# Moving a linear attention stage into the slots of softmax attention and first experts, with the experts' weights streamed per slot

## Chip, cores and metric

The kernel runs on one core of a Trainium2 chip. The metric is the device time in microseconds of one execution. Times before are three executions on the chip; one further execution was recorded by the profiler.

## What is computed

An audio tower with a tokeniser and two layers. The batch is 16 sequences of 250 frames, the width 192. Each block adds its result to `h`; each reads the layer norm of `h`.

```
h = tok(x)                                    # DFT, mel, log, DCT, projection to 192
h = h + softmax_attention(layernorm(h))       # "A": 12 heads, top 100 of 250 kept
h = h + experts0(layernorm(h))                # "B": 8 experts, width 192, top 2, gate*sigmoid
h = h + linear_attention(layernorm(h))        # "C": relu features, 64 per head
h = h + experts1(layernorm(h))                # "D": 16 experts, top 8, gelu

# linear_attention, per sequence and head (d = 16, m = 64)
qp  = relu(q * d**-0.25 @ projection.T) + 1e-3
kp  = relu(k * d**-0.25 @ projection.T) + 1e-3
ctx = kp.T @ v
out = (qp @ ctx) / (qp @ kp.sum(0))
```

Everything is float32 except small masks.

## The kernel before

The five engines (PE for matmuls, DVE for vector work, ACT for activations, POOL, and SP as a DMA queue) each run a program written out by hand; they meet only by semaphores. There is no scheduler. A "batch" below is one of the 16 sequences of 250 frames, kept as two halves of 125 partitions.

**Stages.** First the tokeniser. Then a list of 243 *slots* (`slots()`, numbered T; `T // 12` is i, `T // 4 % 3` is g, `T % 4` is s). In every slot each engine does one piece of softmax attention (a unit is four heads of a batch; it passes through seven groups of four slots) and, from slot 47, one of the 12 pieces of the first experts of a batch (`m0_up`, `m0_first`, `m0_tanh`, `m0_act`, `m0_weigh`, `m0_hidden`, `m0_down`). So 12 slots carry one batch of both. New softmax units end at slot 192 and their last pieces near slot 215; the first experts end at slot 242. After the slots comes the linear attention as a stage of its own, a loop over the 16 batches (`c_body` on PE, ACT and DVE), and then the second experts (`moe`).

**The slot of each engine.** PE: `a_pt` (transposes of the kept weights, waits for DVE), `a_scores`, in one slot of four `a_qk`, `m0_up`, `a_pv`, `m0_down`. DVE: `a_steps` when s is 0, `m0_first` (adds bias and clamps gate and up, reading the PSUM bank that `m0_up` filled a slot earlier), `a_top` (top-k), `m0_act`, `m0_weigh`, `m0_hidden`, `a_keep`, and `a_start_and_rank` when s is 1. ACT: `a_exp`, `a_count` (eight passes over the scores), the copies out of PSUM (`a_pt`, `a_s`, `a_qk`), and `m0_tanh`.

**PSUM.** There are eight banks. `m0_up` writes bank 5 and bank 7 in turn, so it waits for the DVE reads of the slot before the last (`u_set` at 12b+s-1). Softmax attention has banks 0 to 4, the first experts' result is bank 6. The linear attention, being alone, used banks 0 to 7.

**First experts' weights.** `w_b_g`, `w_b_u` and `w_b_d` are loaded once, at the start, and stay in SBUF (1536, 1536 and 1152 KB). Per slot SP sends only the row of routing weights (`spread_rows`, ring of four).

**SBUF of the linear attention.** `qT`, `qp`, `kp` lie in `arena`, whose space softmax attention uses before for its scores; `v` shares `vaug` and the normed input shares `xT`.

## Time and profile before

| | us |
|---|---|
| three runs, median | 2680.43 |
| lowest and highest | 2673.62, 2687.41 |
| the profiled execution, own time | 2691.15 |
| its span, first to last instruction | 2689.1 |
| DVE add that ends slot 62 | 485.0 |
| DVE add of slot 194 | 1548.3 |
| last add of the slots, slot 242 | 1747.3 |
| first router matmul of the second experts | 2055.7 |

Busy shares over the span are PE 90%, DVE 68%, ACT 57%. They are averages over stages that have different limits, so the windows of each stage say more. A line number is that of the kernel before. [...]

### The profile page before, as it was taken

Reading aid. Unit: us, or ns where it says so; the run is one execution under the profiler, and the core shown is the slowest. Engines: PE = TensorE matmul, PEld = TensorE weight load, DVE = VectorE, ACT = ScalarE, POOL = GpSimd, SP = SyncE. Lnnn points to the kernel's source line nnn. Section 1 sums busy time; section 2 is a strip of 40 time slices with the busy share of each in tenths; the row PEclk is TensorE's granted clock in tenths of the full one; section 3 lists DMA queues with packets and bytes.
Section 4 is the critical chain, followed back from the end, with each engine's and each line's share of the span. In section 5 each row is a group of like instructions: output and inputs, shape, how many; then the busy total and the mean of one; then the engine's idle time right before and its main releaser. Section 6 shows DMA issues by size and latency. Waiting matters only on the chain.

```text
span 2689.1 us, 39761 instructions
## 1 busy us (share of the span) xinstructions
PE 2431.5 (90%) x11650; PEld 2052.7 (76%) x11650; DVE 1836.2 (68%) x6330; ACT 1527.3 (57%) x4856; POOL 72.7 (3%) x45
## 2 busy tenths in 40 slices
PE   7778789989998999999998977999997999999999
PEld 3446677777777787877777766878886999999898
DVE  3258899999999999999999998734442322222223
ACT  2398888888788878879888763211111222222222
POOL 0000000000000000000000000000000101110110
PEclk9975578888788878868877778999997999999999
DMA  3000000000010000000000000220000000000000
GB/s 124 0 1 1 1 17 18 14 21 16 13 21 18 18 16 17 17 16 19 19 13 20 16 20 16 47 83 0 0 0 1 4 7 3 6 6 6 3 6 10
DMA packets 34998, 44.09 MB, mean 16 GB/s; under 512 B 6054, under 2 KB 33676, under 8 KB 34060
## 3 DMA queue, kind: packets, MB, share of 16 engines
q1 hardware_dynamic: 32208, 38.57, 5.6%
q10 hardware_dynamic: 2592, 3.33, 0.4%
q8 instruction: 69, 1.13, 0.2%
q14 instruction: 129, 1.06, 0.1%
HBM read 38.43 MB, written 3.20 MB: 15 GB/s over the span
## 4 chain that ended last, share of the span: by engine, by line
PE 44%; DVE 34%; ACT 9%; issue 8%; POOL 2%; DVEq 1%; DMA 1%; another core or an unknown queue 0%; SPq 0%; ACTq 0%; POOLq 0%
PE bank L465 20%; PE bank L714 7%; ACT late L927 5%; DVE late L1362 4%; DVE late L1359 3%; DVE late L1385 3%; PE bank L544 3%; DVE late L1355 3%; DVE late L1247 2%; DVE late L1469 2%; DVE late L1365 2%; DVE extra L1496 2%; PE bank L579 2%; POOL arena L447 2%; PE bank L775 2%
## 5 line engine op out<-in xcount | busy, mean ns | idle before, releaser
L927 ACT ACTIVATE late<-arena,late 125x250 bf16<-125x250 f32 x1152 | 561.5, 494 | 0.0
L1562 DVE TENSOR_TENSOR pair<-pair,arena 128x500 f32<-128x500 f32 x192 | 138.9, 724 | 444.9 <-PE bank L714 354.4
L465 PE MATMUL bank<-xT,late 128*128 128x250 f32 x1536 | 360.8, 377 | 0.0
L579 PEld LDWEIGHTS bank<-vaug,late 125*125 125x125 f32 x1536 | 241.3, 231 | 153.5 <-ACT late L937 139.3
L579 PE MATMUL bank<-vaug,late 125*125 125x17 f32 x1536 | 233.7, 288 | 106.3 <-ACT late L937 105.4
L1041 ACT ACTIVATE pair<-bank 128x500 f32<-128x500 f32 x192 | 112.7, 587 | 382.0 <-PE bank L465 381.9
L544 PE MATMUL bank<-late 16*125 16x251 f32 x768 | 295.8, 519 | 20.6 <-ACT arena L904 19.7
L465 PEld LDWEIGHTS bank<-xT,late 128*128 128x128 f32 x1536 | 286.9, 192 | 26.3
L714 PE MATMUL bank<-late,pair 128*125 128x192 f32 x1536 | 280.4, 326 | 0.0
L714 PEld LDWEIGHTS bank<-late,pair 128*125 128x125 f32 x1536 | 258.3, 187 | 9.2
L465 PE MATMUL bank<-extra,w_b_g 128*128 128x250 f32 x768 | 261.9, 474 | 2.4 <-DVE late L1469 2.4
L465 PE MATMUL bank<-extra,w_b_u 128*128 128x250 f32 x768 | 241.3, 446 | 0.0
L544 PEld LDWEIGHTS bank<-late 16*125 16x125 f32 x768 | 168.3, 242 | 77.8 <-issue 29.8
L927 ACT ACTIVATION_READ_ACCUMULATOR late<-arena,late 125x1 f32 x1152 | 221.5, 192 | 0.0
L945 ACT ACTIVATE late<-arena,late 125x250 f32<-125x250 f32 x384 | 171.2, 496 | 76.9 <-DVE late L1385 76.8
L465 PEld LDWEIGHTS bank<-extra,w_b_g 128*128 128x128 f32 x768 | 168.2, 237 | 60.9 <-issue 34.6
L465 PEld LDWEIGHTS bank<-extra,w_b_u 128*128 128x128 f32 x768 | 181.4, 236 | 31.3
L565 PE MATMUL bank<-w_ident,late 125*125 125x125 f32 x768 | 153.8, 335 | 52.6 <-DVE late L1385 52.5
L927 ACT ACTIVATE pair<-arena,late 125x250 bf16<-125x250 f32 x384 | 187.6, 492 | 15.9 <-DVE late L1233 15.7
L642 PE MATMUL bank<-w_b_d,extra 128*125 128x192 f32 x768 | 192.4, 379 | 0.8 <-DVE extra L1496 0.8
L565 PEld LDWEIGHTS bank<-w_ident,late 125*125 125x125 f32 x768 | 139.2, 240 | 62.8 <-DVE late L1385 62.4
L1385 DVE SCALAR_TENSOR_TENSOR late<-arena,late 125x250 f32<-125x250 f32 x384 | 165.8, 473 | 13.4 <-DVE badi L1298 8.9
(182 smaller groups left out, 3867.6 us busy)
## 6 DMA issues: line engine op xcount, KB each, us to landing
late<-comb_rows SPq DMA_DIRECT2D x128, 125.0 KB, 2.9
late<-comb_rows SPq DMA_DIRECT2D x128, 62.5 KB, 2.6
late<-in_d SPq DMA_DIRECT2D x1, 3072.0 KB, 10.2
out_h<-extra ACTq DMA_DIRECT2D x16, 187.5 KB
late<-in_d SPq DMA_DIRECT2D x1, 2304.0 KB, 15.2
arena<-in_frames SPq DMA_DIRECT2D x1, 1562.5 KB
w_b_g<-in_b_g SPq DMA_DIRECT2D x1, 1536.0 KB
w_b_u<-in_b_u SPq DMA_DIRECT2D x1, 1536.0 KB
```

The lines of the kernel that those rows point to most:

```text
L465: ins = pe.matmul(dst, lhs(t), rhs(t), start=t == 0, stop=t == 1)
L544: ins = pe.matmul(bank[2][0:P, half * (N + 1):(half + 1) * (N + 1)], qk[r:r + DH, qk_slot(u), 0, half * P:half * P + P], qk[r:r + DH, qk_s ...
L565: ins = pe.transpose(bank[3][0:P, kh * N + half * P:kh * N + half * P + P], p_sb[:, s % 2, half, kh * P:kh * P + P], ident[0:P, 0:P])
L579: ins = pe.matmul(bank[4][0:P, at:at + VW], pT[:, s % 2, kh, half * P:half * P + P], vaug[:, p, kh, UH * g + s, :], start=kh == 0, stop=kh ...
L642: ins = pe.matmul(D[0:P, half * C:(half + 1) * C], hid0[:, s % 2, half * P:half * P + P], w["b_d"][:, s, :], start=False, stop=s == 11, sk ...
L714: ins = pe.matmul(D[0:P, half * C:(half + 1) * C], hid[:, s % 2, i, half * P:half * P + P], w["d_2"][:, 2 * s + i, :], start=(s == 0 and i ...
L927: ins = sc.activation(mk[:, n_par(u), t, :] if k == 3 else junk[:, t, :], s_sb[:, ub, t, 0:N], ACT.Sign, bias=thr[:, (n_par(u) + k + 1) % ...
L945: ins = sc.activation(e_sb[:, s % 2, half, :], s_sb[:, ub, t, 0:N], ACT.Exp, bias=nmx[:, ub, t:t + 1], scale=float(DH) ** -0.5)
L1041: sc.activation(gl[:, s % 2, :, :].rearrange("p i n -> p (i n)"), bank[1 + s % 3][:, 0:2 * N], ACT.Gelu_apprx_tanh).then_inc(gelu_set, 1)
L1362: top.mark(dv.match_replace(work[:, t, :], m16[:, t, 0:8], work[:, t, :], -BIG))
L1385: ins = dv.scalar_tensor_tensor(p_sb[:, s % 2, half, :], s_sb[:, ub, t, 0:N], kth[:, t:t + 1], e_sb[:, s % 2, half, :], ALU.is_ge, ALU.mult)
L1562: dv.tensor_tensor(hid[:, s % 2, :, :], gl[:, s % 2, :, :], c, ALU.mult).then_inc(hid_set[1], 1)
```

## The change

The linear attention leaves its own stage and becomes 12 steps per batch inside the slots. For batch b the steps are at slots 12b+65 (`c_normalise`), +66 (transpose), +67 and +68 (`c_qk`), +69 to +74 (`c_feature` 0 to 5), +75 (`c_ctx`), +76 (`c_out`), +77 (transpose of the output), +78 (projection), +79 (add to `h`). The list grows from 243 to 260 slots: slots 216 to 242 hold first experts and linear attention, 243 to 259 linear attention alone. All its PSUM steps but `v` and the transposed input use bank 7, which `m0_up` gives up: `m0_up` now has bank 5 alone and waits for DVE's `m0_first` of the slot it runs in (`u_set` at 12b+s, was one less). `qT`, `qp`, `kp`, `xTc` and `vc` get SBUF of their own. To make room the weights of the first experts are no longer resident: SP fetches 128 + 128 KB for `m0_up` (ring of 3) and 96 KB for `m0_down` (ring of 4) in every slot.

```diff
+CN_AT = END_AT + 3
+CX_AT = CN_AT + 1
+CQ_AT = CX_AT + 1
+CF_AT = CQ_AT + 2
+CC_AT = CF_AT + 6
...
+SLOTS = 12 * (B - 1) + CEND_AT + 1
+GUS, DNS = 3, 4
...
+            def load_up(n):
+                ge(sp, up_ps[0], n + 1 - GUS)
+                s = n % 12
+                for i, name in enumerate(("b_g", "b_u")):
+                    sp.dma_start(wgu[:, n % GUS, i, :, :],
+                                 d[name][:, :, 128 * s:128 * s + 128]).then_inc(wgu_set[n % GUS], 16)
+            def load_down(n):
+                ge(sp, down_ps[0], n + 1 - DNS)
+                sp.dma_start(wdn[:, n % DNS, :], d["b_d"][:, n % 12, :]).then_inc(wdn_set[n % DNS], 16)
...
             def m0_up(b, s):
-                ge(pe, u_set, 12 * b + s - 1)
-                ge(pe, gate_set, 12 * b + s - 1)
-                for i, name in enumerate(("b_g", "b_u")):
-                    ins = two_k(bank[5 + 2 * (s % 2)][:, i * N:(i + 1) * N],
+                n = 12 * b + s
+                pe.wait_ge(wgu_set[n % GUS], 32 * (n // GUS + 1))
+                ge(pe, u_set, n)
+                for i in (0, 1):
+                    ins = two_k(bank[5][:, i * N:(i + 1) * N],
...
+            def c_feature(b, u):
+                if u == 0:
+                    pe.wait_ge(cq_set, 4 * b + 4)
+                else:
+                    pe.wait_ge(f_set, 6 * b + u)
+                F = bank[7]
...
+                step = m0_at(T, CQ_AT)
+                if step:
+                    b, t = step
+                    if t < 2:
+                        c_qk(b, t)
+                    elif t < 8:
+                        c_feature(b, t - 2)
+                    elif t == 8:
+                        c_ctx(b)
+                    elif t == 9:
+                        c_out(b)
...
-            batches(pe, c_body)
...
+            def c_std(b):
+                sc.wait_ge(stat_set[2], b + 1)
...
+                step = m0_at(T, CF_AT + 1)
+                if step:
+                    b, t = step
+                    if t < 6:
+                        c_feature(b, t)
+                    elif t == 6:
+                        c_context(b)
+                    elif t == 7:
+                        divide(1, b, bank[7], co_ps, b + 1)
+                b = at_slot(T, CEND_AT)
+                if b is not None:
+                    add_to_h(3, b, bank[7], proj_ps[1], b + 1, h_set["C"])
```

PE in slot 68 of the steady part, before, from `a_scores` on (names in brackets are the semaphores that the row waits for; `late` holds softmax buffers, `extra` the experts' input and hidden values):

```order
L544 MATMUL bank2<-late 125x251 [waits s_set,qk_set]
L544 MATMUL bank2<-late 125x251
L465 MATMUL bank7<-extra,w_b_g 128x250 [waits gate_set,u_set]
L465 MATMUL bank7<-extra,w_b_g 128x250
L465 MATMUL bank7<-extra,w_b_u 128x250 x2
L579 MATMUL bank4<-vaug,late 125x17 [waits pt_set]
L579 MATMUL bank4<-vaug,late 125x17 x3
L465 MATMUL bank0<-w_a_v,xT 125x192 [waits xt_set0,dl_set0]
L465 MATMUL bank0<-w_a_v,xT 125x192 x3
L642 MATMUL bank6<-w_b_d,extra 125x192 [waits hid_set0]
L642 MATMUL bank6<-w_b_d,extra 125x192
```

The same slot after:

```order
L582 MATMUL bank2<-late 125x251 [waits s_set,qk_set]
L582 MATMUL bank2<-late 125x251
L503 MATMUL bank5<-extra,wgu 128x250 [waits u_set,wgu_set0]
L503 MATMUL bank5<-extra,wgu 128x250 x3
L617 MATMUL bank4<-vaug,late 125x17 [waits pt_set]
L617 MATMUL bank4<-vaug,late 125x17 x3
L503 MATMUL bank0<-w_a_v,xT 125x192 [waits xt_set0,dl_set0]
L503 MATMUL bank0<-w_a_v,xT 125x192 x3
L680 MATMUL bank6<-wdn,extra 125x192 [waits hid_set0,wdn_set2]
L680 MATMUL bank6<-wdn,extra 125x192
L503 MATMUL bank7<-xTc,w_c_qk 128x250 [waits cq_set]
L503 MATMUL bank7<-xTc,w_c_qk 128x250 x3
```

`m0_up` stays at its place in the slot but always has bank 5, and four matmuls of the linear attention stand at the slot's end.

DVE at the start of slot 71, before, where `m0_first` is followed by the top-k:

```order
L1466 TENSOR_SCALAR late<-bank7,w_b_bg 128x250 [waits tanh_set,gc_set,up_ps0]
L1469 TENSOR_SCALAR late<-bank7,bup1 128x250 [waits hid_set0]
L77 ISA [waits top_step]
L1359 MAX late<-late 125x8 x2
L1362 MATCH_REPLACE late<-late 125x250 [waits top_step] x2
```

The same after:

```order
L1549 TENSOR_SCALAR late<-bank5,w_b_bg 128x250 [waits tanh_set,gc_set,up_ps0]
L1552 TENSOR_SCALAR late<-bank5,bup1 128x250 [waits hid_set0]
L1530 TENSOR_SCALAR qp<-bank7 128x500 [waits f_ps]
L77 ISA [waits top_step]
L1402 MAX late<-late 125x8 x2
L1405 MATCH_REPLACE late<-late 125x250 [waits top_step] x2
```

A feature step now stands between `m0_first` and the top-k, and waits for what PE did last in the slot before.

The DMA queue SP, after, two slots of a batch (before, only the `comb_rows` rows stood there):

```order
L440 DMA late<-comb_rows 64x250 [waits gc_set]
L440 DMA late<-comb_rows 64x250
L416 DMA wgu<-in_b_g 128x2x128 [waits up_ps0]
L416 DMA wgu<-in_b_u 128x2x128
L422 DMA wdn<-in_b_d 128x192 [waits down_ps0]
L440 DMA late<-comb_rows 64x250 [waits gc_set]
L440 DMA late<-comb_rows 64x250
L416 DMA wgu<-in_b_g 128x2x128 [waits up_ps0]
```

Each routing row now queues behind three weight transfers that wait for PE.

## Rows read from the trace of the kernel before

**Rows 1.** The page: busy time by engine, and the granted clock in 40 slices.
```profile
PE 2431.5 (90%) x11650; PEld 2052.7 (76%) x11650; DVE 1836.2 (68%) x6330; ACT 1527.3 (57%) x4856; POOL 72.7 (3%) x45
PEclk9975578888788878868877778999997999999999
```

**Rows 2.** Windows: stretch, length, busy (records) by engine, PEclk, DMA share, GB/s.
```profile
485.02:579.50 94.48, 87.14 (x416) 71.34 (x414) 91.61 (x336) 80.00 (x276) 0.00 (x0) 0.84 0.08 18
485.02:1548.34 1063.32, 979.21 (x4458) 809.50 (x4457) 1021.84 (x3718) 876.61 (x3005) 0.00 (x0) 0.80 0.08 17
1548.34:1692.87 144.53, 110.69 (x574) 98.89 (x573) 130.57 (x462) 66.51 (x193) 0.00 (x0) 0.83 0.10 22
1692.87:1747.25 54.38, 52.10 (x272) 46.91 (x270) 44.28 (x136) 13.00 (x29) 0.00 (x0) 1.00 0.19 43
1747.25:2055.66 308.41, 291.06 (x1733) 249.23 (x1733) 129.32 (x329) 55.04 (x165) 0.00 (x0) 0.97 0.05 18
```

**Rows 3.** Timeline of DVE: adds to h that bound those windows (start, length).
```profile
485.02 0.55 DVE L1157 TENSOR_TENSOR h<-h,bank 125x384 f32<-125x384 f32 x1
...
1548.34 0.55 DVE L1157 TENSOR_TENSOR h<-h,bank 125x384 f32<-125x384 f32 x1
...
1747.25 0.55 DVE L1157 TENSOR_TENSOR h<-h,bank 125x384 f32<-125x384 f32 x1 [1.01 <-PE bank L642]
```

**Rows 4.** DVE in the linear attention (groups by form), then an add, then a norm.
```profile
L1599 DVE TENSOR_SCALAR arena<-bank 128x500 f32<-128x500 f32 x48 | 32.6, 679 | 19.7 <-PE bank L775 19.2
L1599 DVE TENSOR_SCALAR arena<-bank 125x512 f32<-125x512 f32 x32 | 22.1, 692 | 15.2 <-PE bank L785 14.8
L1399 DVE TENSOR_TENSOR o_sb<-bank,rsum 125x384 f32<-125x384 f32 x16 | 8.9, 557 | 0.6
L1624 DVE COPY cbd<-bank 64x102 f32<-64x102 f32 x32 | 8.4, 262 | 60.9 <-PE bank L795 60.7
L1397 DVE RECIPROCAL rsum<-bank 125x24 f32<-125x24 f32 x16 | 4.9, 308 | 53.7 <-PE bank L807 53.7
...
1722.17 0.55 DVE L1157 TENSOR_TENSOR h<-h,bank 125x384 f32<-125x384 f32 x1 [1.14 <-PE bank L642]
...
1723.58 0.44 DVE L1466 TENSOR_SCALAR late<-bank,w_b_bg 128x250 f32<-128x250 f32 x1
...
1696.20 0.67 DVE L1455 TENSOR_SCALAR extra<-h,mv,rstd 125x192 f32<-125x192 f32 x2
```

**Rows 5.** PE: projections of the linear attention; windows at full, half and mixed clock.
```profile
L465 PE MATMUL bank<-w_c_p,oT x128: 324/326/681, 1784.5 to 2049.8; 128*125 128x192 f32 x128
...
1800.00:1850.00 50.00, 48.95 (x307) 42.81 (x306) 20.21 (x54) 9.46 (x28) 0.00 (x0) 1.00 0.00 1
...
990.00:1020.00 30.00, 30.00 (x94) 25.15 (x94) 25.50 (x103) 19.64 (x70) 0.00 (x0) 0.50 0.04 10
...
150.00:300.00 150.00, 118.86 (x397) 91.02 (x396) 118.77 (x438) 134.31 (x484) 0.00 (x0) 0.58 0.00 1
```

**Rows 6.** Timelines: PE's up matmuls of a slot with s = 0; DVE's `m0_first`, twice.
```profile
1104.00 1.11 PE L465 MATMUL bank<-extra,w_b_g 128*128 128x250 f32 x4
...
1107.08 0.47 DVE L1469 TENSOR_SCALAR late<-bank,bup 128x250 f32<-128x250 f32 x1
...
1014.87 0.48 DVE L1466 TENSOR_SCALAR late<-bank,w_b_bg 128x250 f32<-128x250 f32 x1 [2.32 <-PE bank L465]
```

**Rows 7.** Timeline of PE in the linear attention: query/key, query features, context.
```profile
1767.61 3.65 PE L465 MATMUL bank<-xT,w_c_qk 128*128 128x250 f32 x16 [0.72 <-ACT xT L871]
...
1759.96 2.99 PE L775 MATMUL bank<-arena,w_c_bd 128*128 128x250 f32 x12 [0.40 <-ACT arena L1065]
...
1771.09 2.76 PE L795 MATMUL bank<-vaug,arena 125*128 125x34 f32 x24
```

**Rows 8.** DMA: routing rows (KB, us to landing); window of the second experts' weights.
```profile
late<-comb_rows SPq DMA_DIRECT2D x128, 125.0 KB, 2.9
...
1755.00:1760.00 5.00, 4.60 (x19) 3.76 (x17) 0.00 (x0) 1.64 (x6) 0.00 (x0) 0.74 0.96 413
```

More of the change, by code:

```diff
@@ L221, in build @@
         st6 = sb("st6", [P, 2, 6])
-        sums = [sb(f"sums{i}", [P, 2, 6]) for i in range(2)]
+        sums = [sb(f"sums{i}", [P, 2, 6]) for i in range(3)]
         mvb = sb("mvb", [P, 2, 2])
@@ L357, in build @@
         bc_set = sem("bc_set")
+        wgu_set = [sem(f"wgu_set{i}") for i in range(GUS)]
+        wdn_set = [sem(f"wdn_set{i}") for i in range(DNS)]
         ring_set = [sem(f"ring_set{i}") for i in range(RING)]
@@ new lines, in c_ctx @@
+            def c_ctx(b):
+                pe.wait_ge(f_set, 6 * b + 6)
+                pe.wait_ge(cv_set, b + 1)
+                for t in range(HEADS // 2):
+                    for half in (0, 1):
+                        ins = pe.matmul(bank[7][:, t * 2 * VW:(t + 1) * 2 * VW],
+                                        kp[:, half, 128 * t:128 * t + 128],
+                                        vc[:, half, 2 * t:2 * t + 2, :],
+                                        start=half == 0, stop=half == 1)
+                ins.then_inc(ctx_ps, 1)
@@ L647, in _, with c_out @@
+            def c_out(b):
+                pe.wait_ge(ctx_set, b + 1)
+                for half in (0, 1):
+                    for t in range(HEADS // 2):
+                        at = (half * HEADS + 2 * t) * VW
+                        ins = pe.matmul(bank[7][0:P, at:at + 2 * VW],
+                                        qp[:, t, half * P:half * P + P], cbd[:, t, :],
+                                        start=True, stop=True)
+                ins.then_inc(co_ps, 1)
             x_transpose(0, 0, 0)
@@ L801, in c_out @@
-            def c_out(b, p):
-                pe.wait_ge(ctx_set, b + 1)
-                ge(pe, o_set[1], b)
-                for half in (0, 1):
-                    for t in range(HEADS // 2):
-                        at = (half * HEADS + 2 * t) * VW
-                        ins = pe.matmul(bank[6][0:P, at:at + 2 * VW],
-                                        qp[:, t, half * P:half * P + P], cbd[:, t, :],
-                                        start=True, stop=True)
-                ins.then_inc(co_ps, 1)
@@ L981, in b_std, with c_x_copy, c_qk, c_v @@
                               bias=c_ln[0:P, :]).then_inc(std_set[1], 1)
+            def c_std(b):
+                sc.wait_ge(stat_set[2], b + 1)
+                sc.activation(std[:, 2 * b:2 * b + 2, :], mv[2][:, 2 * b:2 * b + 2, 1:2], ACT.Sqrt,
+                              bias=c_ln[0:P, :]).then_inc(std_set[2], 1)
+            def c_x_copy(b):
+                sc.wait_ge(xt_ps[2], b + 1)
+                ge(sc, cq_ps, 2 * b)
+                ge(sc, cv_ps, b)
+                sc.copy(xTc[:, 0, :], bank[0][:, 0:N])
+                sc.copy(xTc[:, 1, :], bank[0][:, N:2 * N]).then_inc(xt_set[2], 1)
+            def c_qk(b, i):
+                sc.wait_ge(cq_ps, 2 * b + i + 1)
+                ge(sc, f_ps, 6 * b)
+                for tile in (0, 1):
+                    sc.activation(qT[:, i, tile, :], bank[7][:, tile * N:(tile + 1) * N], ACT.Identity,
+                                  bias=bhalf[:, (0, 1, 2, 7)[2 * i + tile]:(1, 2, 3, 8)[2 * i + tile]],
+                                  scale=float(DH) ** -0.25).then_inc(cq_set, 1)
+            def c_v(b):
+                sc.wait_ge(cv_ps, b + 1)
+                ge(sc, ctx_ps, b)
+                for half in (0, 1):
+                    ins = sc.copy(vc[:, half, :, 0:DH],
+                                  bank[1][0:P, half * C:(half + 1) * C].rearrange("p (a d) -> p a d", a=HEADS))
+                ins.then_inc(cv_set, 1)
             def m0_tanh(b, s):
@@ L997, in _ @@
                     o_copy(0, i - 3, bank[0])
+                b = at_slot(T, CX_AT + 1)
+                if b is not None:
+                    c_x_copy(b)
+                step = m0_at(T, CQ_AT + 1)
+                if step and step[1] < 2:
+                    c_qk(*step)
+                b = at_slot(T, CQ_AT + 1)
+                if b is not None:
+                    c_v(b)
+                b = at_slot(T, CP_AT)
+                if b is not None:
+                    o_copy(1, b, bank[7])
                 if s and unit(i, g, p, 4 - s):
@@ L1013, in _ @@
                     b_std(b)
+                b = at_slot(T, END_AT + 1)
+                if b is not None:
+                    c_std(b)
                 b = at_slot(T, X_AT)
@@ L1548, in _ @@
                     normalise(0, i + 1, 1 - p)
+                b = at_slot(T, CN_AT)
+                if b is not None:
+                    c_normalise(b)
                 b = at_slot(T, LG_AT + 2)
```

288 lines of the change are left out of this document (122 added, 166 removed).

## The prediction

> **What bounds the kernel now.** Start with the page. PE is busy 90% of the span and the granted clock is low in the first half [rows 1]. That is an average over stages, so read the windows next. In the 11 batches of slots 62 to 194 one batch takes 1063.3/11 = 96.7 us, with DVE busy 96% and PE 92% at a mean clock of 0.80 [rows 2, 3]. The shortest batch takes 94.5 us, of which DVE is busy 91.6, the rest being gaps between its dependent instructions [rows 2]. So 94.5 us is what DVE alone needs, and waits for others add 2.2 us. In slots 218 to 242 PE binds: busy 52.1 of 54.4 us at clock 1.00 [rows 2]. The linear attention stage is bound by PE too: 308.4 us from the last add of the slots to the second experts, PE busy 291, DVE 129 [rows 2, 3]. Its idle DVE is what the change can fill; but DVE in the slots is not idle, so only a part of the 308 us is gained.
>
> **What the stage gives back.** The 308.4 us from slot 242's add to the first router matmul go, except two things. From the last projection (start 2049.8 [rows 5]) to 2055.7 are 6 us of closing add, norm and transpose that stay. And slots 243 to 259 are new: linear attention of the last batch, a chain in one bank. Its length, an estimate from rows: norm, square root, transposes and copies 4.5; query/key matmuls 3.65 and two ACT copies 5.3; six features in turn, each 2.99/3 of PE, 0.68 of DVE and 0.5 for two handovers, 13; context 2.76 + 0.54 + 0.6, the output matmuls alike with 0.87 of divide, 8.1; transpose, copy, projection 3.3; and 6.5 of waiting until the batch before it has left bank 7 [rows 4, 7]. That is 41. Saved: 308.4 - 6 - 41 = 261 us. The second experts' weights are fetched after slot 242 too. They move at 413 GB/s [rows 8], so their 10752 floats per partition, 5376 KB, need 13 us and hide behind the 41.
>
> **What DVE gets in the slots.** Per batch: three features at 0.68 and three at 0.69, of which back-to-back instructions overlap 0.09, so 3.6; context copies 0.54; reciprocal and divide 0.9; the add with statistics 1723.58 - 1722.17 = 1.4; reciprocal and norm 0.8 [rows 4]. Sum 7.2. The floor of a batch rises from 94.5 to 101.7 us. All of it is on the path. ACT gets some 4 us of copies at 82% busy (877 of 1063) [rows 2]: 84% of 102, no bound. Its extra square root stands beside the one it has, in the same slot.
>
> **What PE gets.** In its own stage a batch took (2049.8 - 1784.5)/15 = 17.7 us of PE at full clock, and 1733/16 = 108 records [rows 2, 5]. In the slots a batch has 4458/11 = 405 records. PE does 307 records in 50 us at full clock and 94 in 30 us when saturated at half clock, 6.14 and 3.13 per us [rows 5]. So 513 records need 84 us at full clock, 93 at a mean of 0.90 (a fifth of the time at half), 104 at 0.80, 164 at 0.50. Before, 405 needed 82 at 0.80. PE thus comes near DVE's 101.7. Which clock will it get? Less loaded stretches have less: 2.6 records per us go with 0.58, 4.2 with 0.80, 5.0 with 1.00 [rows 2, 5]. At 107 us a batch would have 4.8 per us, by these rows about 0.95; I take 0.90.
>
> **What the handshake adds.** `m0_up` now waits for DVE's `m0_first` of the same slot. When s is 0, `a_steps` stands before `m0_first`: PE began its up matmuls at 1104.0, and DVE's second read ended at 1107.6 [rows 6]. That is 3.5 us of new PE idle, three times a batch, 10.5, if PE is not late anyway. Behind the wait are queued `a_pv`, `m0_down`, the linear step, and next slot's `a_pt` and `a_scores`, for which ACT and DVE wait. Conversely DVE's feature step waits for PE's last work of the slot before, where earlier only the middle of that slot was needed; already before, DVE stood 2.3 us for the up matmuls in a half-clock stretch [rows 6], in which it was busy only 25.5 of 30 us [rows 5]. The price lies between 0 above the new floor (PE always ahead) and PE's 104 + 10.5 = 114.5 (clock as before, every stall paid). With 93 + 10.5 = 103.5 of PE time against 101.7 of DVE time, locked slot by slot, I take 5.3 us above the floor: 107 us per batch, where 405 records against 94.5 cost 2.2. It lies nearer the floor since at 0.90 PE is not over it by much.
>
> **The weight stream.** 352 KB per slot in three transfers, beside one routing row. A 125 KB row lands in 2.9 us, and the DMA engines are busy 8% at 17 GB/s [rows 2, 8]. 352 KB per 8.9 us are 40 GB/s more; at the same cost per byte, 19% busy, at twice that for shorter packets 38%. The up weights are asked for about two slots, 17 us, before use. The cover is gone only where slots are near 3 us; in slots 218 to 242, 3.7 us each after the change, I price it at 0 and at most 1 us per slot. The upper bound of 24 us is in the range. [...]
>
> **The sum**, on the profiled execution's 2691.2 us:
> - linear attention stage: -261
> - slots 67 to 194, 127/12 = 10.6 batches at +10.3: +109
> - slots 194 to 218, where DVE is busy 131 of 144.5 and PE 111 [rows 2]: two batches of C, 7.2 of DVE in the first, 12 of PE in the second: +20
> - slots 218 to 242, PE-bound at full clock: 2 x 17.7 = +35
> - start, slots 0 to 66, second experts: 0 (the resident weights were loaded behind the tokeniser)
>
> Total -97: 2594 us. The profiled execution lies 0.4% above the median of the runs, 2680.4; on that scale 2584 us.
>
> **Rivals.**
> 1. *DVE's floor and nothing more.* PE, almost without idle time, is granted the full clock and stays ahead: 84 us of matmul in a batch of 102.7. For it: clock 1.00 wherever PE works without pause [rows 2, 5]. Against: the handshake itself makes pauses. -261 + 64 + 15 + 35 = -147: 2534 us. [...]
> 2. *The clock stays at 0.80 and half of the stalls are paid.* A batch takes 112: -261 + 162 + 25 + 38 = -36: 2645 us. For it: DVE lost time in the half-clock stretch.
> 3. *Slower than before.* Each s = 0 wait drops the clock, PE works through the rest at half clock, and all of DVE's feature steps wait for it. Price: batch over 116, since (261 - 55)/10.6 = 19.4 us per batch eat the gain. With 10.5 of stall, PE must do 513 records in 105.7 us, 4.85 per us, which is a mean clock below 0.79: only a little under that of now. At a batch of 120 it is 2731 us, 2720 scaled. For it: 0.58 at 150 to 300 us. Against: the denser the records, the higher the clock.
> 4. *The change doesn't do what it says*: the stream of weights stalls every `m0_up`, and slots take some us more. The two slots of lead speak against it; it would add to rival 2 or 3.
>
> **Chances.** Forecast (batch 105 to 110, 2560 to 2620) 0.50; rival 1, 0.15; rival 2, 0.19; rival 3, 0.12; rival 4, 0.04. The range 2540 to 2660 takes in the forecast, the upper part of rival 1 and most of rival 2. About 0.5% is what a measurement can tell from no change. Faster by more than that (under 2667): forecast, rival 1, most of rival 2, 0.83. Within it 0.04. Slower 0.13.
>
> **What would show it.** Adds to `h` 107 us apart in the steady part (102 to 103: rival 1; 112 and more: 2 or 3). Mean clock there 0.90. PE waits on DVE's second `m0_first` instruction, longest where s is 0. No wait of PE on weight transfers. About 90 us for slots 218 to 242, some 45 from slot 242's add to the router. The prediction is wrong if ACT, held by the copies that now stand before its counting, becomes what DVE waits for, or if the DMA waits are not small.

## The result: slower, and where the time went

| | us |
|---|---|
| kernel after, median of 4 | 2710.06 |
| kernel before beside it, median of 4 | 2682.15 |
| ratio, with its 95% interval | 1.0118 [1.0074, 1.0163] |
| the profiled execution of after, own time | 2707.71 |
| its span | 2705.7 |

The change makes the kernel 1.2% slower. The prediction, 2584 us with a range of 2540 to 2660, was wrong in its sign; the outcome is that of its third rival. Of all runs in this document one, of the kernel with DVE's reads later (2630.3 us), was in the chip's slower state and is left out of its median. The page of after (the kernel after the change), busy time and PEclk (the granted clock in tenths of full speed), as in [rows 1]:

```profile
PE 2400.3 (89%) x11650; PEld 2046.7 (76%) x11650; DVE 1830.1 (68%) x6297; ACT 1532.9 (57%) x4873; POOL 73.1 (3%) x46
PEclk9755578889788787988899887778996999999999
```

PE leaves the same 11650 records in about the same busy time (2400.3 against 2431.5 us), so the page does not show where the time went. The windows do (columns as in [rows 2]). Their bounds are DVE's adds to `h` of slots 62, 74, 194, 218 and 242 and the first router matmul of the second experts:

```profile
481.02:582.77 101.75, 91.58 (x459) 76.88 (x458) 95.81 (x344) 85.08 (x293) 0.00 (x0) 0.87 0.24 59
582.77:1734.47 1151.70, 1027.49 (x5131) 871.72 (x5130) 1005.20 (x3562) 833.95 (x2839) 0.00 (x0) 0.85 0.21 52
1734.47:1917.25 182.78, 155.13 (x801) 138.54 (x802) 145.66 (x498) 72.60 (x212) 0.00 (x0) 0.84 0.25 65
1917.25:2011.55 94.30, 90.46 (x493) 79.63 (x491) 59.00 (x172) 21.56 (x52) 0.00 (x0) 0.98 0.40 100
2011.55:2074.40 62.85, 46.74 (x178) 36.33 (x178) 14.19 (x38) 5.39 (x17) 0.00 (x0) 0.63 0.22 88
```

Against [rows 2], stage by stage:

| stretch | before | after | measured | predicted |
|---|---|---|---|---|
| slots 62 to 194 | 1063.3 | 1253.5 | +190.1 | +109 |
| slots 194 to 218 | 144.5 | 182.8 | +38.3 | +20 |
| slots 218 to 242 | 54.4 | 94.3 | +39.9 | +35 |
| slot 242 to the router | 308.4 | 62.9 | -245.6 | -261 |
| start, and second experts | | | -6.1 | 0 |
| sum | | | +16.6 | -97 |

These are two single executions, 16.6 us apart; the medians are 27.9 us apart (before's profiled execution lies 9 us above its median).

The stage gave back 246 of the expected 261 us. The steady slots took most of it: the ten batches of slots 74 to 194 take 115.2 us each, not 107. PE's waits in these ten batches (what PE was about to do, who released it; total, times, longest):

```profile
PE bank L503 <- DVE late L1552: 106.4, 53, 6.7
PE bank L617 <- ACT late L981: 17.8, 30, 1.9
```

L503 here is `m0_up`'s first matmul, L1552 the second instruction of DVE's `m0_first`, L617 is `a_pv`. By slot, the waits for `m0_first` are 47.7 us where s is 0 (24 of 30 slots) and 58.4 us where s is 2 (27 of 30); the other slots have 0.3. Now add: PE is busy 1027.5 us, and waits 106.4 + 17.8. That is 1151.7, the whole window, so PE is idle for no other reason, and a batch is PE's busy time (102.7 us) plus its two waits (12.4). Such a sum does not by itself say that PE binds: it closes for before too (892.1 busy and 76.9 waiting in 968.8 us, in the first experiment below), where DVE was busy 96%. What it says is where the 18.3 us went that a batch grew by: 13.5 to PE's busy time, 4.7 to its waits. DVE, which bound the kernel before, is now busy only 1005 of 1152 us. It waits for PE 110 us in these ten batches, where before it waited 6. The longest are:

```profile
DVE h L1200 <- PE bank L503: 33.5, 10, 4.9
DVE kp L1530 <- PE bank L729: 32.9, 15, 3.2
DVE rsum L1441 <- PE bank L749: 27.4, 10, 6.0
```

These three are the linear attention's add (PE side: its projection), its feature step and its reciprocal (PE side: its output matmuls). Two neighbouring slots in the timelines of PE and DVE show how one wait makes the next; the last two rows are windows of the first slot and of the next:

```profile
1419.23 2.75 PE L503 MATMUL bank<-extra,wgu 128*128 128x250 f32 x8 [3.00 <-DVE late L1552]
1421.78 1.70 PE L617 MATMUL bank<-vaug,late 125*125 125x17 f32 x8
1424.19 1.49 PE L680 MATMUL bank<-wdn,extra 128*125 128x192 f32 x4
1425.47 2.23 PE L503 MATMUL bank<-w_c_p,oT 128*125 128x192 f32 x8
```
```profile
1418.62 0.47 DVE L1552 TENSOR_SCALAR late<-bank,bup 128x250 f32<-128x250 f32 x1
1423.66 0.47 DVE L1552 TENSOR_SCALAR late<-bank,bup 128x250 f32<-128x250 f32 x1
1427.73 0.55 DVE L1200 TENSOR_TENSOR h<-h,bank 125x384 f32<-125x384 f32 x1 [3.60 <-PE bank L503]
```
```profile
1419.23:1427.70 8.47, 8.47 (x34) 8.05 (x35) 4.87 (x14) 6.11 (x23) 0.00 (x0) 0.60 0.06 17
1429.22:1435.05 5.83, 5.83 (x38) 5.48 (x37) 5.36 (x24) 2.76 (x8) 0.00 (x0) 1.00 0.18 48
```

DVE's routing of the experts stood ahead of `m0_first`, which ended at 1419.1. PE had been idle 3.00 us for it. After that it took 2.75 us for the slot's four up matmuls, eight records in the trace (1.96 in the next slot), and 1.49 for the four records of the down projection's two (0.82 in the next slot), at a mean granted clock of 0.60 (1.00 in the next slot), and came to the projection at 1425.5. DVE came to the add at 1424.1 and was idle 3.60 us for the projection. Each engine has now waited for the other inside one slot.

### The profile page after: what moved, and what is told of

It is laid out like the page before. It is cut to its first block, busy times and chain, and to the rows that moved or that the text cites. A ratio compares the mean times of both kernels' runs of the same rounds, so it can differ in the third digit from the quotient of the medians.

```text
span 2705.7 us, 40334 instructions
## 1 busy us (share of the span) xinstructions
PE 2400.3 (89%) x11650; PEld 2046.7 (76%) x11650; DVE 1830.1 (68%) x6297; ACT 1532.9 (57%) x4873; POOL 73.1 (3%) x46
## 4 chain that ended last, share of the span: by engine, by line
PE 48%; DVE 32%; issue 9%; ACT 8%; POOL 2%; DVEq 1%; DMA 1%; another core or an unknown queue 0%; SPq 0%; ACTq 0%; POOLq 0%
PE bank L503 22%; PE bank L847 7%; ACT late L971 4%; DVE late L1428 4%; PE bank L617 4%; PE bank L680 3%; DVE late L1405 3%; DVE late L1290 3%; DVE late L1402 2%; PE bank L582 2%; DVE late L1408 2%; PE bank L749 2%; POOL arena L485 2%; DVE late L1552 2%; PE bank L729 1%
## 5 line engine op out<-in xcount | busy, mean ns | idle before, releaser
L503 PE MATMUL bank<-extra,wgu 128*128 128x250 f32 x1536 | 442.4, 439 | 149.9 <-DVE late L1552 149.9
L503 PEld LDWEIGHTS bank<-extra,wgu 128*128 128x128 f32 x1536 | 326.7, 221 | 234.4 <-issue 190.8
L503 PE MATMUL bank<-xT,late 128*128 128x250 f32 x1536 | 360.6, 377 | 0.0
L1133 ACT ACTIVATE pair<-bank 128x500 f32<-128x500 f32 x192 | 112.7, 587 | 382.7 <-PE bank L503 382.5
L617 PEld LDWEIGHTS bank<-vaug,late 125*125 125x125 f32 x1536 | 245.0, 233 | 103.9 <-ACT late L981 89.0
L503 PEld LDWEIGHTS bank<-xT,late 128*128 128x128 f32 x1536 | 286.6, 192 | 26.1
L617 PE MATMUL bank<-vaug,late 125*125 125x17 f32 x1536 | 234.2, 288 | 62.2 <-ACT late L981 62.2
L582 PE MATMUL bank<-late 16*125 16x251 f32 x768 | 263.3, 470 | 21.4 <-ACT arena L948 20.5
L582 PEld LDWEIGHTS bank<-late 16*125 16x125 f32 x768 | 151.7, 219 | 71.9 <-issue 27.4
L981 ACT COPY late<-bank 125x500 f32<-125x500 f32 x192 | 108.9, 567 | 153.1 <-PE bank L603 153.0
L680 PE MATMUL bank<-wdn,extra 128*125 128x192 f32 x768 | 191.7, 378 | 0.0
L1428 DVE SCALAR_TENSOR_TENSOR late<-arena,late 125x250 f32<-125x250 f32 x384 | 166.1, 475 | 13.5 <-DVE badi L1341 8.9
L948 ACT COPY arena<-bank 125x502 f32<-125x502 f32 x192 | 110.5, 576 | 81.4 <-PE bank L582 80.5
L1405 DVE MATCH_REPLACE8 late<-late 125x250 f32<-125x250 f32 x384 | 151.8, 403 | 0.0
L603 PEld LDWEIGHTS bank<-w_ident,late 125*125 125x125 f32 x768 | 129.6, 222 | 27.9 <-issue 20.0
## 6 DMA issues: line engine op xcount, KB each, us to landing
late<-in_d SPq DMA_DIRECT2D x1, 2304.0 KB, 16.6
```

Of the source, the lines that this page charges most:

```text
L503: ins = pe.matmul(dst, lhs(t), rhs(t), start=t == 0, stop=t == 1)
L582: ins = pe.matmul(bank[2][0:P, half * (N + 1):(half + 1) * (N + 1)], qk[r:r + DH, qk_slot(u), 0, half * P:half * P + P], qk[r:r + DH, qk_s ...
L603: ins = pe.transpose(bank[3][0:P, kh * N + half * P:kh * N + half * P + P], p_sb[:, s % 2, half, kh * P:kh * P + P], ident[0:P, 0:P])
L617: ins = pe.matmul(bank[4][0:P, at:at + VW], pT[:, s % 2, kh, half * P:half * P + P], vaug[:, p, kh, UH * g + s, :], start=kh == 0, stop=kh ...
L680: ins = pe.matmul(D[0:P, half * C:(half + 1) * C], hid0[:, s % 2, half * P:half * P + P], wdn[:, n % DNS, :], start=False, stop=s == 11, s ...
L1133: sc.activation(gl[:, s % 2, :, :].rearrange("p i n -> p (i n)"), bank[1 + s % 3][:, 0:2 * N], ACT.Gelu_apprx_tanh).then_inc(gelu_set, 1)
```

## The experiments

All times are medians, beside medians of before between 2683 and 2686 us. "Batch" is the mean of the ten batches of slots 74 to 194. Windows and waits are of one profiled execution each.

**One bank without the linear attention.** The kernel before, with only the handshake of the change. The linear attention keeps its stage.

```diff
-                ge(pe, u_set, 12 * b + s - 1)
-                ge(pe, gate_set, 12 * b + s - 1)
+                ge(pe, u_set, 12 * b + s)
...
-                    ins = two_k(bank[5 + 2 * (s % 2)][:, i * N:(i + 1) * N],
+                    ins = two_k(bank[5][:, i * N:(i + 1) * N],
```

> The kernel before with only the one-bank handshake of the change: m0_up always writes bank 5 and waits for DVE's m0_first of the same slot; the weights stay resident and the linear attention keeps its own stage. If the handshake costs something by itself (theory), PE waits about 10 us per batch for m0_first, the mean clock of the slots falls below 0.80, and the kernel is 10 to 50 us slower than before (2682), since without the linear attention PE has some 14 us of slack per batch. If the handshake only hurts once PE is full (rival), the time is within 10 us of before. If it is the handshake alone that ate the gain, it would be 100 us or more slower.

Measured: 2749.8 us, 1.0231 [1.0194, 1.0268]. The window of the ten batches:

```profile
578.47:1596.44 1017.97, 905.31 (x4050) 755.71 (x4050) 932.47 (x3382) 799.37 (x2740) 0.00 (x0) 0.77 0.07 16
```

PE's wait for `m0_first` in it:

```profile
PE bank L465 <- DVE late L1468: 93.4, 39, 8.3
```

The same window of before:

```profile
579.50:1548.34 968.84, 892.06 (x4042) 738.16 (x4043) 930.23 (x3383) 796.61 (x2731) 0.00 (x0) 0.79 0.08 17
```

And all of PE's waits in it. They are for ACT's copies and DVE's kept weights; for `m0_first` there is hardly one:

```profile
PE bank L579 <- ACT late L937: 48.3, 36, 3.6
PE bank L565 <- DVE late L1385: 26.6, 19, 3.6
PE bank L465 <- DVE late L1469: 1.2, 1, 1.2
PE bank L579 <- DVE o_sb L1399: 0.8, 1, 0.8
```

So the handshake alone costs 66 us, more than the 10 to 50 expected, and 4.9 us in each batch, although the work is the same and DVE's busy time too (932 and 930 us). Of the 4.9, 3.6 are more idle time of PE (112.7 against 76.8 us) and 1.3 more busy time, at 0.77 instead of 0.79.

**The weight stream alone.** The kernel before, with rings of 3 and 4 and the three transfers per slot; `m0_up` keeps its two banks, and no other part of the change is in.

```diff
+                    if n + 2 < 12 * B:
+                        load_up(n + 2)
+                    if n + 1 < 12 * B:
+                        load_down(n + 1)
```

> The kernel before with only the weight stream: two PSUM banks for m0_up, the linear attention in its own stage, but the first experts' weights fetched per slot. Theory: no PE instruction waits for a weight transfer, the time is within 5 us of before. Rival (the stream disturbs engines or delays the routing rows): 20 us or more slower, with batches above 98 us.

Measured: 2696.8 us, 1.0051 [1.0035, 1.0068]. Windows of slots 62 to 194 and 194 to 242, the last 24 of these by themselves, then a wait of PE:

```profile
478.81:1544.55 1065.74, 977.88 (x4457) 809.69 (x4455) 1022.51 (x3717) 875.57 (x3005) 0.00 (x0) 0.80 0.25 62
1544.55:1756.05 211.50, 169.43 (x840) 148.80 (x840) 175.36 (x597) 79.37 (x221) 0.00 (x0) 0.86 0.38 99
1689.85:1756.05 66.20, 58.40 (x274) 49.83 (x272) 44.68 (x136) 12.98 (x29) 0.00 (x0) 0.95 0.55 144
```
```profile
PE bank L492 <- DMA wgu<-in_b_u: 5.9, 6, 2.2
```

Slots 62 to 194 take 1065.7 us, 1063.3 before [rows 2]: next to nothing. The 13 us, between the two expectations, lie behind slot 194 (211.5 against 198.9), and 12 of them in slots 218 to 242: 66.2 against 54.4 us, or 2.8 us a slot where before had 2.3. The wait row is of 1690 to 1756 us; it accounts for about half.

**Two banks with the linear attention.** The kernel after, but `m0_up` alternates between banks 5 and 6 and waits for the slot before. To make bank 6 free, the down projection is written just ahead of `m0_up` into the bank that `m0_up` then overwrites. Its result is left out: DVE adds `h` to itself in its place. The matmuls are all there.

```diff
+                ge(pe, u_set, n - 1)
+                if n >= 3:
+                    m0_down(*divmod(n - 3, 12), bank[5 + n % 2])
                 pe.wait_ge(wgu_set[n % GUS], 32 * (n // GUS + 1))
-                ge(pe, u_set, n)
...
-                    ins = two_k(bank[5][:, i * N:(i + 1) * N],
+                    ins = two_k(bank[5 + n % 2][:, i * N:(i + 1) * N],
```

> The changed kernel with the double buffer of m0_up back and everything else in place. To free a bank, the down projection of the first experts is left out as a result: its matmuls are still issued, but directly in front of m0_up into the bank that m0_up then overwrites, and the add of their sum to h adds h to itself. m0_up alternates between banks 5 and 6 and waits only for m0_first of the slot before the last. Theory (the same-slot wait and what it does to the clock are what made a batch 115 us instead of 107): batches fall to 103 to 107 us, the clock of the slots rises above 0.88, the whole takes 2580 to 2630 us. Rival (PE has too much work at this clock in any case): batches stay at 112 or more and the time within 30 us of 2710.

Measured: 2571.0 us, 0.9588 [0.9568, 0.9607].

```profile
570.63:1629.81 1059.18, 965.43 (x5131) 816.97 (x5129) 1001.57 (x3562) 831.15 (x2839) 0.00 (x0) 0.90 0.22 57
```

The time is 9 us under the expected range. With the same 5131 records a batch takes 105.9 us. No PE wait on `m0_first` is left. (PE has a new one there, 42.4 us in ten batches, once a batch ahead of the first down matmuls at their earlier place; so what follows is if anything low.) So the handshake costs the changed kernel 139 us, twice what it costs the kernel before, and all else in it is worth -113 us. In a batch the handshake costs 9.3 us, of which only 3.0 are idle time of PE (124.2 against 93.8 us in ten batches); 6.2 are PE's busy time, 1027.5 against 965.4 us for the same records. The clock is 0.90, as the prediction had it for a kernel with the handshake.

**The read earlier.** The kernel after, with DVE's `m0_first` at the head of the slot, ahead of `a_steps`, the routing and the divide.

```diff
             for T, i, g, s, p in slots():
                 old, last = unit(i, g, p, 5), unit(i, g, p, 6)
+                was, new = m0_at(T, UP_AT + 2), m0_at(T, UP_AT + 1)
+                if new:
+                    m0_first(*new)
                 if s == 0:
...
-                was, new = m0_at(T, UP_AT + 2), m0_at(T, UP_AT + 1)
-                if new:
-                    m0_first(*new)
```

> The changed kernel with m0_first at the head of DVE's slot, ahead of a_keep 3, a_steps, the router, the divide and the adds, which it followed. Nothing is left out. Theory: PE's wait for it shrinks from 10.6 to 2 to 5 us per batch, batches come to 107 to 111 us, the whole to 2620 to 2680 us. Rival (the position in the slot does not matter, PE only waits elsewhere): within 15 us of 2710.

Measured: 2582.8 us, 0.9629 [0.9596, 0.9661]. The ten batches, and PE's wait in them:

```profile
579.69:1644.11 1064.42, 974.33 (x5127) 821.59 (x5125) 1000.53 (x3562) 831.12 (x2839) 0.00 (x0) 0.90 0.23 56
```
```profile
PE bank L503 <- DVE late L1552: 63.4, 37, 4.4
```

Three moved lines take 127 us off, nearly all that two banks give, and more than was expected. The waits for `m0_first` fall only from 10.6 to 6.3 us a batch, not to the 2 to 5 of the theory. Of the 8.7 us that a batch gains, 3.4 are idle time of PE and 5.3 its busy time (974.3 against 1027.5 us). This version computes all that the kernel computes and beats both kernels.

**The read earlier, elsewhere.** First only where s is 0, in front of `a_steps`, which was the one place that the prediction charged.

```diff
-                if new:
+                if new and s:
                     m0_first(*new)
...
                 if s == 0:
+                    if m0_at(T, UP_AT + 1):
+                        m0_first(*m0_at(T, UP_AT + 1))
```

> The changed kernel with m0_first at the head of DVE's slot only where s is 0, ahead of a_keep 3 and the threshold step a_steps. If the wait at s = 0 is the costly one, as the prediction had it (3.5 us, three times a batch), this gets most of the gain of the full move: 2590 to 2620 us. If the waits of the slots with router, divide and adds (s = 2) matter as much (rival), it stays above 2640.

Measured: 2645.3 us, 0.9854 [0.9831, 0.9877], batch 109.9. Half the gain, less than expected and as the rival had it. The ten batches, and PE's wait in them:

```profile
596.65:1695.62 1098.97, 984.09 (x5129) 840.86 (x5128) 1002.04 (x3563) 833.93 (x2839) 0.00 (x0) 0.87 0.22 55
```
```profile
PE bank L503 <- DVE late L1552: 105.1, 32, 6.5
```

The waits with s = 0 are gone, but those with s = 2, where DVE comes late from `a_start_and_rank` of the slot before or has the routing or the divide first, have grown from 58.4 to 101.0 us. So in sum PE waits for `m0_first` as long as in after (106.4 us), and the kernel is still 65 us faster: what fell is PE's busy time, from 1027.5 to 984.1 us at 0.87 instead of 0.85, and its wait for ACT, from 17.8 to 5.7 us.

Then the kernel before with one bank and the early read, to see the same remedy without the linear attention:

```diff
+                was, new = m0_at(T, UP_AT + 2), m0_at(T, UP_AT + 1)
+                if new:
+                    m0_first(*new)
                 if s == 0:
```

> The kernel before with one bank for m0_up and m0_first early in DVE's slot; linear attention in its own stage, weights resident. One bank alone cost 66 us. Theory (position of m0_first is what makes one bank dear): 5 to 20 us above before, 2690 to 2705, batches near 97.5 us. Rival (one bank costs by serialising the two engines wherever the read stands): above 2730.

Measured: 2713.4 us, 1.0113 [1.0089, 1.0138]. The handshake costs 30 instead of 66 us, between the two expectations.

**DVE's reads of the linear attention later.** The early read, and DVE's linear steps (features, context, divide, add) behind the top-k instead of ahead of it, since they wait for PE's last work of the slot before.

```diff
                     divide(0, i - 2, bank[4], pv_ps, 12 * (i - 1))
-                was, new = m0_at(T, UP_AT + 2), m0_at(T, UP_AT + 1)
-                if new:
-                    m0_first(*new)
+                if old:
+                    a_top(old, s)
+                    if s % 2:
+                        a_picked(old, s)
                 step = m0_at(T, CF_AT + 1)
                 if step:
...
                     add_to_h(3, b, bank[7], proj_ps[1], b + 1, h_set["C"])
-                if old:
-                    a_top(old, s)
-                    if s % 2:
-                        a_picked(old, s)
```

> The kernel with m0_first early in every slot, and in addition DVE's reads of the linear attention (features, context, divide, add to h) moved behind the top-k of the slot, so that PE has some 3.5 us more for the step before. Theory (DVE's waits in those reads, still about 3 us per batch, are real cost): batches of 103 to 105 us instead of 106.4, in all 20 to 30 us faster than 2583. Rival (later reads make PE's next step in bank 7 wait at the slot's end instead): within 10 us of 2583 or slower.

Measured: 2613.4 us (2590.8, 2613.4 and 2628.3), 0.9699 [0.9643, 0.9754], 31 us slower than the early read alone. The profiled execution is the slowest of the three; its batch takes 109.4 us. DVE now waits at another place, and PE waits for the features in bank 7, as the rival has it:

```profile
584.46:1678.48 1094.02, 1020.10 (x5129) 860.58 (x5128) 1001.46 (x3562) 832.04 (x2847) 0.00 (x0) 0.86 0.22 55
```
```profile
DVE late L1549 <- PE bank L503: 27.7, 14, 5.7
```
```profile
PE bank L729 <- DVE qp L1530: 12.1, 7, 5.8
PE bank L729 <- DVE kp L1530: 11.6, 8, 1.6
```

The idea that these reads are placed badly is not borne out. PE is idle for less of the time (74 of 1094 us; 90 of 1064 with the early read alone) and still slower: the same records at 0.86 instead of 0.90.

**The read a slot earlier still.** The early read, and in slots with s = 2 `m0_first` already at the end of the slot before, ahead of `a_start_and_rank`.

```diff
-                if new:
+                if new and (s != 2 or T == UP_AT + 1):
                     m0_first(*new)
...
                 if s == 1:
+                    if m0_at(T, UP_AT):
+                        m0_first(*m0_at(T, UP_AT))
                     a_start_and_rank(unit(i, g, p, 1), unit(i, g, p, 4))
```

> The changed kernel with the first experts' first step on VectorE at the head of the slot, and for the slots with s=2 (its waits are the ones left, some 3.3 us each where the router stands in front) one slot earlier still, ahead of the start of the next batch and its ranks. Nothing is left out. Theory (the read of the one bank, late behind VectorE's other work, is the cost): 63 us of these waits become under 45, the batch falls from 106.4 to 103-105 us, time 2545-2575. Rival (what is left is not this wait; TensorE's matmuls of the slot in front are not done in time, so VectorE itself waits for them at the new place, and everything behind it is later): a new wait of VectorE on the first experts' matmuls over 15 us, batch 106-109, time 2580-2620.

Measured: 2674.6 us, 0.9960 [0.9940, 0.9979], 92 us slower than the early read alone: the rival, and more than it said. Window and the two waits of ten batches:

```profile
598.47:1728.00 1129.53, 1039.46 (x5125) 877.04 (x5124) 1001.11 (x3563) 829.47 (x2840) 0.00 (x0) 0.85 0.21 53
```
```profile
PE bank L503 <- DVE late L1552: 33.0, 28, 2.3
```
```profile
DVE late L1549 <- PE bank L503: 50.2, 20, 3.6
```

PE's wait for `m0_first` is halved, as aimed at, and DVE waits 50 us for the up matmuls of the same slot, with `a_start_and_rank` behind it. One engine's wait was turned into the other's. PE's idle time in all is the same as with the early read alone (90.1 us in both), since its wait for ACT grew from 20.4 to 43.8 us; the whole 65 us between the two windows is PE's busy time, at 0.85 instead of 0.90.

**The wait moved on PE's side.** DVE's program is that of after. In slots with s = 0 and 2, PE does `m0_up` behind `a_pv` and the slot's transposes, so ready work fills the wait.

```diff
                 step = m0_at(T, UP_AT)
-                if step:
+                if step and not (s in (0, 2)):
                     m0_up(*step)
...
+                step = m0_at(T, UP_AT)
+                if step and (s in (0, 2)):
+                    m0_up(*step)
                 step = m0_at(T, DOWN_AT)
```

> The changed kernel with VectorE's program untouched; only on TensorE, in the slots with s=0 and s=2, the first experts' up matmuls stand behind the softmax attention's second product, the router and the transposes of the slot, just ahead of the down matmuls, instead of ahead of them. Nothing is left out. Theory (what costs is TensorE blocked with ready work queued behind the wait): the wait of 106 us falls under 60, the batch from 115.2 to 106-110 us, time 2600-2660. Rival (the up matmuls only end later, and VectorE, which reads them at the next slot's start, and the down and feature matmuls behind them are late instead): VectorE's waits grow from 105 us to over 150, batch 113 or more, time 2690-2740.

Measured: 2683.4 us, 0.9997 [0.9981, 1.0014], batch 112.3 in the profiled execution, which is the fastest of ten (2667.8 us). And with the early read, for s = 2 alone:

```diff
-                if step:
+                if step and not (s == 2):
                     m0_up(*step)
```

> The changed kernel with VectorE's first step at the head of the slot (the version of 2583 us), and on TensorE, in the slots with s=2 alone, the up matmuls behind the slot's other softmax work. Nothing is left out. Theory: these waits are 3.3 us, twelve in four batches' worth of slots; with ready work done in them the wait falls from 63 to under 35 us, batch 104-106 instead of 106.4, time 2555-2580. Rival (VectorE reads at the head of the next slot, so it now waits for the later up matmuls, as it did where it was asked to read a slot earlier): a wait of VectorE on them over 20 us, batch 107 or more, time 2590-2640.

Measured: 2647.2 us, 0.9875 [0.9836, 0.9913], batch 111.0, so 64 us slower than the early read alone. The PE waits of the ten batches, of the first and then of the second of these kernels:

```profile
PE bank L617 <- ACT late L984: 77.5, 36, 4.5
PE bank L503 <- DVE late L1555: 37.3, 23, 6.4
```
```profile
PE bank L617 <- ACT late L984: 90.3, 38, 3.6
PE bank L503 <- DVE late L1555: 9.0, 8, 2.3
```

The wait on DVE shrinks as expected, and neither theory had what comes: `a_pv` waits for ACT's copy of the transposed weights that PE wrote at the slot's start. `m0_up` stood between the two and was the cover of that copy. Without it 17.8 us (20.4 with the early read) become 77.5 and 90.3.

**Useless matmuls in the wait.** The kernel after, and three times a batch, in the slots with s = 0 (the first experts' pieces 1, 5 and 9, the `n % 4 == 1` of the code), ahead of the wait, eight matmuls whose result nothing reads.

```diff
+                if n % 4 == 1 and 12 < n < 12 * B - 36:
+                    for j in range(WARM):
+                        pe.matmul(bank[6][:, 2 * C:512], wgu[:, n % GUS, 0, 0, :], wgu[:, n % GUS, 1, 0, :],
+                                  start=False, stop=False, skip_group_check=True)
```

> The changed kernel, order unchanged, with eight extra 128x128x128 matmuls per slot with s = 0 in front of m0_up's wait, in columns of bank 6 that nothing reads; they fill part of the 3.5 us in which PE stands. If the loss comes by way of the clock (idle PE, half clock, late PE), the clock of the slots rises from 0.85 to near 0.9 and the time falls by 30 us or more to below 2680. If it is the serial wait itself, the extra work helps nothing and costs where PE is late: 2710 to 2740.

Measured: 2667.6 us, 0.9921 [0.9893, 0.9949]: 43 us faster than after, with more work.

```profile
588.56:1709.05 1120.49, 1025.53 (x5610) 882.47 (x5611) 1004.19 (x3563) 833.81 (x2839) 0.00 (x0) 0.90 0.21 54
```

PE has 561 records a batch instead of 513 and is busy the same 102.6 us, at 0.90 instead of 0.85. The eight, sixteen records, take 1.95 us where the clock is full:

```profile
724.23 1.95 PE L663 MATMUL bank<-wgu 128*128 128x128 f32 x16
```

So some 6 us a batch of extra work cost no busy time. The waits on `m0_first` fall by 32 us in ten batches (from 47.7 to 10.3 where s is 0, where they are filled in part). This shows that the handshake costs by the clock too, beside the waiting. With the early read in place, four such matmuls a time:

```diff
+                if n % 4 == 1 and 12 < n < 12 * B - 36:
+                    for j in range(4):
```

> The changed kernel with the first step at the head of the slot, and 4 matmuls of 128 columns that nothing reads ahead of the first experts' matmuls in every slot with s=1 (144 of them are there, the wait that is longest there). Nothing is left out of the result. If the clock still costs time at 0.90 in the softmax part, the extra work gives some of it back: granted clock there 0.92 or more, time 2555-2575. If with short waits the clock is no longer what costs, the matmuls are paid for by themselves, 4 x 12 x 0.06 us a batch, or nothing where they stand in the wait: time 2583-2600, clock within 0.01 of 0.90.

(The text on record names s = 1 and twelve places a batch. They are the same three places a batch as above. Its 0.06 us for a matmul is shown by no run: the row above has 1.95 us for eight, 0.24 each.)

Measured: 2610.6 us, 0.9701 [0.9672, 0.9730], clock 0.89, 28 us slower than without. A batch is 2.3 us longer; three times four of these matmuls are about 3 us of work at full clock (half of the 1.95 above, three times). Here the extra work is paid and nothing comes back.

## Why the prediction was wrong, step by step

**What bounds the kernel now; what the stage gives back.** Right in what it says of before. The PE-bound slots 218 to 242 came near (+40 for +35). Slots 194 to 218 have the same fault as the steady ones: PE waits 23.7 us for `m0_first` there, which had no term. Of the tail, 47 us (41 and 6) were predicted and 62.9 came. Two terms are mis-sized. The last batch was to have bank 7 for its first matmuls 4.5 + 6.5 = 11 us after the add of slot 242, when the batch before has left it. But that batch still had features, context, output, transposes, projection and add to do at 2011.6, so the last one starts at 2031.5, 20 us later. And the chain of the last batch was priced from rows at full clock, but the clock of this window is 0.63, so it takes 7 us more. Its context matmuls take 5.33 us, 2.76 in [rows 7]:

```profile
2031.54 1.93 PE L503 MATMUL bank<-xTc,w_c_qk 128*128 128x250 f32 x8 [0.74 <-DVE h L1200]
2052.53 5.33 PE L738 MATMUL bank<-vc,kp 125*128 125x34 f32 x24 [0.78 <-DVE kp L1530]
```

PE stands for 0.6 to 1.0 us ahead of each link of this chain; whether this is why the clock is low was not tested. Together this is 16 us of the miss.

**What DVE gets.** Right in size: the ten batches before have 93.0 us of DVE, 7.2 were predicted on top, and 100.5 was measured. The overlap of 0.09 us between neighbouring instructions is there in the trace of before: an instruction of 0.47 us starts at 1719.58, the next one at 1719.96. But no kernel of these reached the floor of 101.7; the nearest has 105.9. ACT: 79.7 busy a batch and 4 predicted on top, 83.4 measured. (83.7 us are 82% of 102, not 84%; nothing hangs on it.)

**What PE gets.** This is the step that failed: 93 us of matmul a batch were predicted and 102.7 came. Two errors are in it. First, the rate: 6.14 records per us was read where the linear attention runs alone. In the slots, busy time times clock is 1027.5 x 0.85/10 = 87.3 us a batch for 513 records, 5.9 per us; the forecast had 84 us. It could have been seen in the window of before, where 4458/(979.2 x 0.80) gives 5.7. Second, and larger, the clock: 0.90 was taken and it was 0.85. It was read off the records per us, 4.8 of them for a batch of 107 us, so the clock came from the batch length that it was to help find. At the 4.5 per us that came, the same rows [rows 2] would have said about 0.86. The 0.90 is right for the changed kernel without the handshake (two banks) or with the early read: what the step left out is that the handshake itself lowers the clock, here from 0.90 to 0.85. For the same records PE is busy 965.4 us without it and 1027.5 with it.

**What the handshake adds.** The number for the waiting was right, 10.5 us a batch priced and 10.6 measured, but by luck: the charge was three waits of 3.5 us where s is 0, and half of what was measured (4.8 us) is there; the rest is where s is 2, which was charged nothing. The 93 + 10.5 = 103.5 of PE was then held against DVE's 101.7 and the result put 3.5 us above the larger, for locking. Measured, PE's terms are 102.7 + 12.4 = 115.2 us with nothing added, and DVE's 100.5 no longer sets the pace. Of the 8.2 us missed per batch, +5.7 are the clock (87.3/0.85 against 87.3/0.90), +4.0 the rate, +1.9 more waiting; the 3.5 us that were added for locking must come off. Over ten batches that is about the 81 us by which slots 62 to 194 miss.

That the handshake is the cause, and not the linear attention's load on DVE or the stream, is shown three times: taken out of after it gives 139 us back, with DVE's read earlier 127 us, and put into before it costs 66.

**The weight stream.** Right: no cost where slots are 8 us or longer, and 13 us in the run of the stream alone, inside the 24 that were allowed. In after, whose slots 218 to 242 take 3.9 us, no matmul of PE waits for a weight transfer; one of its weight loads there waits 1.1 us. In the run of the stream alone the DMA share of slots 62 to 194 rises from 8% to 25% while 62 GB/s are moved instead of 17: no more per byte than before, so that the doubling for shorter packets, 38%, does not come true. A transfer takes 3.0 or 1.9 us to land in after's trace, 3.1 or 2.0 in that of the stream alone, where three of them fit into a slot of 2.8 us. So they overlap. After's rows:

```profile
wgu<-in_b_g SPq DMA_DIRECT2D x192, 128.0 KB, 3.0
wdn<-in_b_d SPq DMA_DIRECT2D x192, 96.0 KB, 1.9
```

**The rivals.** Rival 3 came true, at 0.12. Its mechanism was told rightly in the main: waits, part of the time at half clock, DVE's linear steps behind. But not every wait is where s is 0, and not all feature steps wait: 19 of the 60 in ten batches do. Its price, "batch over 116" for slower than before, was nearly exact: 115.2 with 16 us more in the tail and 18 more in slots 194 to 218. It got its low chance from the sentence that PE would need a mean clock under 0.79; with the true rate and waits 0.85 was enough. The two-bank kernel is what the forecast describes (batch 105.9, clock 0.90, 2571 us). Rival 1, a batch of 102.7 at full clock, came in no kernel, and its ground "clock 1.00 wherever PE works without pause" was read wrongly: in [rows 5] PE is busy 30.00 of 30 us at 0.50.

## What to carry to other kernels

When a change makes two engines hand over inside one slot, write each engine's batch as its busy time at the clock that it will have, plus every wait, and do not let a "floor" of another engine stand for it. Find batch and clock together: a clock that is read off a hoped-for batch confirms the hope. For an operation that reads a PSUM bank which PE needs back, try the head of its engine's slot first: here that was worth 127 us and cost three moved lines. A slot earlier still, or later work on PE's side, gave 92 and 64 us of it back: in ten batches DVE then waited 50.2 us for the up matmuls, or PE 90.3 us for ACT's copy that they had covered. Take an engine's rate from the stage in which the work will run, not from the cleanest stage of the trace.

## What the runs showed of the hardware that was not expected

Useless matmuls made the kernel 43 us faster: 561 records a batch at a clock of 0.90 took PE no longer than 513 at 0.85.

But a PE that is never idle can stay at half clock. So it was before the change [rows 5], and so it is in after, 29 us long:

```profile
926.00:955.00 29.00, 29.00 (x96) 23.92 (x95) 19.46 (x72) 12.82 (x39) 0.00 (x0) 0.50 0.16 35
```

Why, no run here settles.

The share of idle time does not order the clock either. In the ten batches PE is idle 8.9% at 0.90 with two banks, 8.5% at 0.90 with the early read, but 6.8% at 0.86 with DVE's linear reads later and 8.0% at 0.85 with the read a slot earlier. The records per us nearly do (4.2 at 0.79 before, 4.5 at 0.85, 4.7 at 0.86 and 0.87, 4.8 at 0.90), but for given work they are the batch length in other words, so this explains nothing. What decides was not settled: the part of the loss that goes by the clock is measured here (about 6 us a batch) and not explained.
